# Filler matmuls on a 32x32 tile, and four more of them between the second pointwise stage and the first attention tiles

### Which function is being tuned?

```python
x = x + _L0_conv_ref(_gn(x), L0_conv_W, L0_conv_b)          # grouped 3x3 conv, 8 groups, output order changed
x = x + _L1_conv_ref(_gn(x), L1_conv_weight, L1_conv_bias)  # pointwise: einsum('oi,nihw->nohw') + bias
x = x + _L2_conv_ref(_gn(x), L2_conv_w_qkv, L2_conv_w_lin, L2_conv_b_lin, 16)
x = x + _L3_conv_ref(_gn(x), L3_conv_w_qkv, L3_conv_w_lin, L3_conv_b_lin, 16)

def _L2_conv_ref(x, w_qkv, w_lin, b_lin, n_heads):          # _L3_conv_ref is the same
    ...
    qkv = (xt @ w_qkv.T).reshape(b, n, n_heads, 3 * d_head)
    q, k, v = jnp.split(qkv, 3, axis=-1)
    q = _rope(q)
    k = _rope(k)
    q = jax.nn.softmax(q, axis=-1) * scale
    k = jax.nn.softmax(k, axis=-2)
    context = jnp.einsum('bnhd,bnhe->bnde', k, v)           # 16x16 for each token
    o = jnp.einsum('bnhd,bnde->bnhe', q, context)
    ...
    return jnp.einsum('bchw,oc->bohw', o, w_lin[:, :, 0, 0]) + b_lin[None, :, None, None]
```

### Which lines change?

`keep_clock_small` is new: its filler multiplies a 32x32 tile of ones by 32x512 ones, on rows 0 to 31 and columns 0 to 31 of the array, where `keep_clock` uses all 128x128. The eight fillers behind pointwise 0 and the two and three of tile 0 now take the small form; those of the last tiles and the six at the start keep the large one. `pointwise` is given its quarters, so that pointwise 1 can be cut in halves. Four small fillers are new: behind q of tile 0, behind each half of pointwise 1, and between q of tile 1 and kv of tile 2. They write banks `W` and `CT`.

```diff
-            def pointwise(b):
+            def pointwise(b, quarters):
                 for m in range(CH):
                     pe.wait_ge(ts_done[m], b + 1)
-                for q in range(4):
+                for q in quarters:
...
+            def keep_clock_small(n, bank=SPARE):
+
+                for _ in range(n):
+                    pe.matmul(bank[0:CG, :], ones[0:CG, 0:CG], ones[0:CG, :], start=True, stop=True, tile_position=(0, 0))
+
...
-            pointwise(0)
+            pointwise(0, range(4))
             pe.wait_ge(ts_done[1], B)
-            keep_clock(8)
+            keep_clock_small(8)
...
             kv(first)
             q(first)
-            pointwise(1)
+            keep_clock_small(1, W)
+            pointwise(1, range(2))
+            keep_clock_small(1, CT)
+            pointwise(1, range(2, 4))
+            keep_clock_small(1, CT)
             kv(second)
             q(second)
+            keep_clock_small(1, CT)
             kv(third)
             q(third)
...
                 if t.t == 0:
-                    keep_clock(2, OT)
+                    keep_clock_small(2, OT)
...
                 if t.t == 0:
-                    keep_clock(3, CT)
+                    keep_clock_small(3, CT)
```

### Where does the old version spend its time?

One profiled execution on the slowest core, in us unless ns is written; L12 is line 12 of the kernel. 1 busy time (PEld: TensorE's weight loads), 2 busy tenths in 40 slices (PEclk: granted clock), 3 DMA queues, 4 the chain that ended last, 5 costly groups with the idle time before them and its releaser, 6 DMA issues.

```text
span 264.9 us, 7448 instructions; the slowest of 8 cores (260.1 to 264.9 us)
## 1 busy us (share of the span) xinstructions
PE 224.6 (85%) x3154; PEld 140.7 (53%) x3154; DVE 218.1 (82%) x472; ACT 138.7 (52%) x231; POOL 150.0 (57%) x146
## 2 busy tenths in 40 slices
PE   0969999999998799797895699797955998989784
PEld 0427764454455548465482466474633575575452
DVE  2593766989999679999999969999898499999832
ACT  1022011039108497696873855685838286975950
POOL 9101017116273647778676538667676368697772
PEclk9979899998899999999999779999996899999999
DMA  6952442004000000000000000000010010010112
GB/s 163 275 200 51 153 118 85 0 0 158 0 0 5 0 4 4 4 0 2 0 5 0 0 4 2 0 2 4 2 40 0 2 43 32 10 42 2 42 40 82
DMA packets 5248, 10.45 MB, mean 39 GB/s; under 512 B 736, under 2 KB 2784, under 8 KB 5216
## 3 DMA queue, kind: packets, MB, share of 16 engines
q1 hardware_dynamic: 5216, 9.98, 12.4%
HBM read 7.88 MB, written 2.10 MB: 38 GB/s over the span
## 4 chain that ended last, share of the span: by engine, by line
DVE 32%; PE 20%; ACT 18%; POOL 14%; issue 8%; DMA 6%; SPq 1%; ACTq 0%; DVEq 0%; POOLq 0%
PE pair L235 7%; POOL RA L794 7%; ACT C L427 6%; ACT V L417 6%; DVE KT L647 6%; POOL RA L799 5%; ACT E L407 5%; PE pair L304 4%; DVE total L632 3%; DVE bn L499 3%; DMA bl_sb<-bl 3%; PE pair L290 3%; DVE RA L618 3%; DMA XR<-xr 3%; PE pair L280 2%
## 5 line engine op out<-in xcount | busy, mean ns | idle before, releaser
L427 ACT ACTIVATE C<-pair 32x512 f32<-32x512 f32 x64 | 40.6, 635 | 49.9 <-PE pair L304 49.3
L290 PE MATMUL pair<-wq_sb,XN 128*128 128x512 f32 x128 | 59.9, 611 | 0.0
L794 POOL TENSOR_TENSOR RA<-RA,RB 128x512 f32<-128x512 f32 x32 | 40.5, 1275 | 13.0 <-DVE RB L620 12.9
L799 POOL TENSOR_TENSOR RA<-RA,peak 128x512 f32<-128x512 f32 x32 | 33.9, 1061 | 19.6 <-DVE peak L628 19.6
L417 ACT ACTIVATE V<-VT 32x512 f32<-32x512 f32 x64 | 40.2, 628 | 1.1
L379 ACT ACTIVATE XN<-X,norm 128x256 f32<-128x256 f32 (+1 forms) x36 | 21.8, 660 | 30.6 <-DVE norm L492 30.5
L290 PEld LDWEIGHTS pair<-wq_sb,XN 128*128 128x128 f32 x128 | 23.8, 194 | 25.9 <-issue 24.8
L329 PE MATMUL pair<-o_sb,wl_sb 128*128 128x256 f32 x128 | 33.4, 406 | 1.6 <-ACT lin_sb L439 1.6
L304 PE MATMUL pair<-V,KT 128*32 128x64 f32 x1024 | 18.8, 224 | 17.6 <-DVE KT L647 17.5
L304 PEld LDWEIGHTS pair<-V,KT 128*32 128x32 f32 x1024 | 16.5, 110 | 29.5 <-issue 29.5
L255 PE MATMUL pair<-ones 128*128 128x512 f32 x50 | 25.8, 657 | 6.8 <-DMA XR<-xr 6.8
(11 more groups left out here) (63 smaller groups left out, 335.5 us busy)
## 6 DMA issues: line engine op xcount, KB each, us to landing
XR<-xr SPq DMA_DIRECT2D x8, 306.0 KB, 8.4
X<-x SPq DMA_DIRECT2D x4, 512.0 KB, 5.4
y<-lin_sb SPq DMA_DIRECT2D x7, 256.0 KB, 2.2
wq_sb<-wq SPq DMA_DIRECT2D x2, 768.0 KB, 5.7
w_sb<-w SPq DMA_DIRECT2D x1, 640.0 KB, 8.9
wl_sb<-wl SPq DMA_DIRECT2D x2, 256.0 KB, 6.1
w_sb<-w SPq DMA_DIRECT2D x1, 256.0 KB, 3.0
rope_sb<-rope SPq DMA_DIRECT2D x1, 256.0 KB, 6.3
```

The source lines that it names most:

```text
L290: last = pe.matmul(kv_pair[t.t][:, u * BANK:(u + 1) * BANK], XN[t.batch][:, k, t.j * C + u * P:t.j * C + (u + 1) * P], wq_sb[:, t.layer, k ...
L427: last = act.activation(C4[rows, cg].rearrange("p a e b -> p a b e"), CT[rows, :].rearrange("p (s b e) -> p b s e", s=S, b=TB), ACT.Copy, ...
L794: pool.tensor_tensor(ra, ra, RB[w][t.t % 2][:], ALU.add).then_inc(add_done[w], 1)
L799: pool.tensor_tensor(ra, ra, spread(peak, t, w), ALU.subtract).then_inc(sub_done[w], 1)
```

### How fast was the old version?

| | before |
|---|---|
| time, median of 2 runs | 266.39 us (266.3 to 266.48) |
| profiled execution: time | 266.76 us |
| profiled execution: span of the slowest core | 264.9 us |
| spans of the 8 cores | 260.1 to 264.9 us |
| mean granted TensorE clock of the slowest core | 0.950 |
| TensorE matmul busy | 224.6 us (85%) |
| VectorE busy | 218.1 us (82%) |
| ScalarE busy | 138.7 us (52%) |
| GpSimd busy | 150.0 us (57%) |
| the 50 passes of the fillers (L255) | 25.8 us |

### What happened to the run time?

Run time went up by 3.6%.

The changed kernel takes 276.09 us (median of 9 runs, 275.53 to 276.87) against 266.45 us for the kernel before (median of 8). The ratio is 1.0359, with a 95% interval of 1.0338 to 1.038: slower by 9.6 us. The forecast was 267.9 us, with 270.8 us as its upper bound.

The account below looks back on a forecast made before the run. VectorE was taken to set the pace where the change acts, though TensorE is busy. Four fillers of 3.4 us delay tile 0's context by 2.8 us; 2.8 - 1.0 - 0.3 = +1.5 us gives 267.9 us, range 264.9 to 270.8 us.

Parts of the forecast that it names:

- keep their length: All fillers that only change size, from 128x128 to 32x32, were to take as long as before, at no cost.
- a half clock at the first kv: Opposite risk: 32x32 tiles fail to hold the clock in the eight fillers ahead, costing some 3 us, near 271 us.
- 3.4 us of passes: Four new small fillers ahead of tile 0's context matmuls, each 2 x 0.43 = 0.86 us.
- 0.65 us that TensorE had in hand: Gap between the end of tile 2's q at 79.07 us and the start of tile 0's context at 79.72.
- 1 us given back by the clock: Light passes restore part of the 0.81 clock around pointwise 1 and the kv behind; at most about 2 us.
- 0.3 us swallowed: Part of the delay to tile 0's context absorbed afterwards; little, since K transpose, context and ScalarE's copies are on the chain.
- Only part: Light passes between dense work at 0.81, pointwise 1 and the kv behind, return 1 us of at most about 2 us.

### Why was the prediction wrong?

**Main cause, and the step that failed: the 32x32 fillers do not hold the clock.** The prediction let the fillers that only change their size "keep their length" and gave them no cost in its sum. It named the opposite, a half clock at the first kv (the attention input product of tile 0), only as a risk of about 3 us ending near 271 us, just outside its own upper bound of 270.8 us. It happened on every core. With the eight fillers behind pointwise 0 put back to 128x128 and all else as changed, the kernel took 270.64 us, a ratio of 1.0168 to the kernel before instead of 1.0359: 5.1 us of the 9.6 us lost. With these eight alone made small, the kernel took 271.26 us, a ratio of 1.0184, so 4.9 us. During them the granted clock went to 0.50, the level of 1.2 GHz. The risk was priced by the first kv alone, and that price was right: 6.47 us against 3.60 us on the slowest core. The larger part on that core was the fillers' own passes, 11.60 us against 7.62 us: they were still running at half clock when the kv's input, written from 51.28 us on, had been there for some 5 us. Together, q of tile 0 ended 6.3 us later (66.21 against 59.90 us).

What the fillers lacked was rows of the array, not columns. Changed alone, the eight at 128 rows by 32 columns kept the clock at 1.00 and cost nothing (median span of the undisturbed cores 263.4 us against 263.7 us before); at 32 rows by 128 columns the clock fell to 0.50 and the span was 267.6 us. Why the rows decide is not shown.

The Trainium skill, TensorE: Matmul & The Clock Gate, section "What's actually happening", says that "the default state is throttled, and activity releases the throttle". The trace agrees for idling: without any fillers there the first kv took 6.53 us behind 5.96 us of it. It also shows that a busy TensorE is not enough: TensorE was 2.00 us busy in every 2 us window of the small fillers while its clock stood at 0.50, and the first kv behind them took 6.57 us.

**Missed altogether: the same fall behind the five small fillers of tile 0.** The prediction took no cost for them. Two kernels that differ only in their size, both with the four fillers in between and with the eight at 128x128, took 270.64 us with small and 268.00 us with large ones, so 2.6 us. With the small ones the granted clock from 90 to 94 us was 0.50 to 0.63 on the 8 cores, with the large ones 1.00. On the slowest cores the context of tile 1 took 1.93 us instead of 1.15 and the linear step of tile 0 3.78 us instead of 2.00, and with the small ones both lie on the chain that ended last.

**Nearly right: the four fillers in between.** The prediction had 3.4 us of passes, 0.65 us that TensorE had in hand, 1 us given back by the clock and 0.3 us swallowed, for +1.5 us. Alone, with every other filler at 128x128, they gave 268.0 us, a ratio of 1.0077, so 2.1 us. A filler took 0.97 us against 0.86 forecast, 3.9 us for four. The clock gave back 3.9 - 0.65 - 1.96 = 1.3 us, where 1.96 us is how much longer it took from the first kv to the context of tile 0. Nothing of the delay was swallowed behind it.

**Right in direction, undersized: the clock in the dense stretch.** "Only part" of the 0.81 was to go. On every core of the three profiled executions with light fillers between the dense parts it went altogether in pointwise 1 (8 passes in 3.70 us). In three without them it stayed, on every core (16 passes in 7.17 to 8.29 us). The Trainium skill, TensorE: Matmul & The Clock Gate, section "Seeing it yourself", describes a current limit of 13/16 of the clock for dense matmuls on three or more cores of a die, which all-ones operands do not trip. The trace agrees in part: dense pointwise work was granted 0.81, which is 13/16, and the ones fillers behind it in the kernel before went from 0.81 back to 1.00. On another chip, two kernels without light passes kept 1.00 through the same dense work on 4 and on all 8 of their cores, so there the measurement differs from the page. The cause of the 0.81 was not tested further. The clock also gave nothing back later: with the four fillers alone the slowest core was granted 0.83 from 140 to 160 us and 0.66 from 200 to 210 us, as in the kernel before.

The three parts measured apart, 4.9 us for the eight, 2.6 us for tile 0's five and 2.1 us for the four, add up to the 9.6 us; each is known to within about 1 us, so that the sum fits this well is in part luck. The eight small fillers alone delayed the context of tile 0, counted from the start of pointwise 0, by 2.5 to 6.3 us on the 8 cores against the mean before, and by 4.5 us on average, which agrees with the 4.9 us of the kernel.

### What carries over to other kernels?

In this kernel a filler matmul was only as good as the granted clock that it left behind: read the clock and the length of the first real matmul after it, not the busy share. To make a filler lighter here, columns could be taken away (128 rows by 32 columns kept 1.00), rows could not (32 rows by 128 columns fell to 0.50). A filler that does not hold the clock also has a price of its own, since it runs at the low clock and stands in front of work whose input is ready, so it can be worse than idling: the eight small fillers cost 4.9 us and leaving them out cost 2.2 us.

### What did the runs show of the hardware that was not expected?

- Eight float32 fillers on a 32x32 tile, back to back, had the granted clock fall from 0.81 or more to 0.50 while TensorE counted as fully busy; their later passes lasted 1.056 us instead of 0.587 us.
- The same number of passes on 128 rows by 32 columns kept 1.00 and took 7.05 us, and on 32 rows by 128 columns took 9.47 us and fell to 0.50.
- 32x32 passes that go to all 16 places of the array in turn, in the grouped convolution, were granted 0.81 to 1.00 from 20 to 38 us.
- Two light passes (0.97 us) before and between the halves of pointwise 1, and after them, went with a granted clock of 1.00 on all 8 cores where 0.81 had been before. A spell at half clock ahead of the dense stretch did not do the same on that chip: on the slowest core the 0.81 came back some 5 us later. On another chip the dense stretch kept 1.00 behind such a spell on all 8 cores.
